# Gathering each edge's source row once, in aligned groups of 1,024 edges, and passing the sums through DRAM

### Which function is being tuned?

```python
def _layer(h, efeat, src, dst, W1, b1, W2, b2, W3, b3):
    m = (h[src] + efeat) @ W1 + b1
    score = jnp.sum(h[dst] * m, axis=-1)
    smax = jax.ops.segment_max(score, dst, num_segments=N_NODES)
    smax = jnp.where(jnp.isfinite(smax), smax, 0.0)
    w = jnp.exp(score - smax[dst])
    denom = jax.ops.segment_sum(w, dst, num_segments=N_NODES)
    wsum = jax.ops.segment_sum(w[:, None] * m, dst, num_segments=N_NODES)
    neigh = wsum / jnp.maximum(denom, 1e-30)[:, None]
    deg = jax.ops.segment_sum(jnp.ones_like(score), dst, num_segments=N_NODES)
    self_msg = jnp.where((deg == 0)[:, None], h @ W3 + b3, h @ W2 + b2)
    x = self_msg + neigh
    return jnp.where(x >= 0, x, x * NEG_SLOPE)

h = _layer(x, edge_attr, src, dst, ...layer 0)
h = _layer(h, edge_attr, src, dst, ...layer 1)
x = _layernorm(x + h)
x = _layernorm(x + hyperbolic_neighbour_sum(x, edge_weight, src, dst))
```

### What was edited?

Edges are cut into 49 aligned groups of 1,024 (the last is shorter), 8 consecutive edges to a partition. For a group SyncE loads source indices and edge features, GpSimd gathers the rows with 8 indirect DMAs of 128 rows, VectorE adds all of it with one instruction in place of one per block, and SyncE writes the 512 KB to a DRAM tensor `g`. A block's window of 192 edges is then read from `g`. The destination indices are read from the input; the interleaved pairs are gone. The flag has one more condition: no block's first edge lies more than 512 behind 128 times its number. For VectorE the groups run 16 blocks ahead, SyncE's writes 15 and its loads for groups 30; a window's read waits until the group of the block 5 further on has landed. The ring for windows has 16 slots, that for groups 4.

```diff
...
 SW = SJ * P
 HG = 4
 UN = 8
+DRIFT = 4
+GT = 8
+GSLOTS = 4
+GROUPS = -(-E // (P * GT))
+TAIL = (E - (GROUPS - 1) * P * GT) // GT
+WIN = 16
 HI, LO = 13, 32
 HC = 28
 XW = 132
...
-                link(nc.vector.tensor_copy(flag[:, :], few[:, 2:3]))
+                if is_dst:
+
+                    link(nc.vector.tensor_tensor(tmp[:, 0:nb], off[:, 0:nb], consts["block_row"][:, 0:nb], ALU.subtract))
+                    link(nc.vector.reduce_max(few[:, 1:2], tmp[:, 0:nb], AX.X))
+                    link(nc.vector.tensor_scalar(few[:, 3:4], few[:, 1:2], float(DRIFT * P), None, ALU.is_le))
+                    link(nc.vector.tensor_tensor(few[:, 2:3], few[:, 2:3], few[:, 3:4], ALU.mult))
+                link(nc.vector.tensor_copy(flag[:, :], few[:, 2:3]))
...
     CB, CQ = 2 * P, 2 * P + 4
     AQ = CQ + P
     AHEAD = 6
+    RING = GSLOTS * GT
+    ADD, PUT, GET = 2 * GT, 2 * GT - 1, 4 * GT - 2
+    LOADED = 4
     ctx = ExitStack()
     with ctx:
         sb = lambda name, shape, dt: ctx.enter_context(nc.sbuf_tensor(f"q{l}_{name}", shape, dt))
...
-        rec = sb("rec", [LANES, UN, 2, 2], I32)
+        rec = sb("rec", [LANES, UN, 2], I32)
+        idx = sb("idx", [P, GSLOTS, GT], I32)
+        hs = sb("hs", [P, GSLOTS, GT, P], F32)
+        eg = sb("eg", [P, GSLOTS, GT, P], F32)
-        hs = sb("hs", [LANES, UN, 2 * P], F32)
-        ev = sb("ev", [LANES, UN, 2 * P], F32)
-        g = sb("g", [LANES, UN, 2 * P], F32)
+        g = sb("g", [LANES, WIN, 2 * P], F32)
...
-        s_rec, s_ev, s_hsa, s_hsb = (ring(n) for n in ("rec", "ev", "hsa", "hsb"))
-        (s_g, s_loc, s_pen, s_T, s_evT, s_A, s_evA, s_S, s_mx, s_M, s_nM, s_exp, s_Wt, s_evW, s_G, s_evG, s_N,
+        s_rec = ring("rec")
+        s_win = [sem(f"win{k}") for k in range(WIN)]
+        s_idx, s_ea, s_hs, s_put = ([sem(f"{n}{k}") for k in range(GSLOTS)] for n in ("idx", "ea", "hs", "put"))
+        (s_added, s_loc, s_pen, s_T, s_evT, s_A, s_evA, s_S, s_mx, s_M, s_nM, s_exp, s_Wt, s_evW, s_G, s_evG, s_N,
-            sem(n) for n in ("g", "loc", "pen", "T", "evT", "A", "evA", "S", "mx", "M", "nM", "exp", "Wt", "evW", "G",
+            sem(n) for n in ("added", "loc", "pen", "T", "evT", "A", "evA", "S", "mx", "M", "nM", "exp", "Wt", "evW", "G",
+        def turns(eng, body, ahead, behind):
+            fast_turns(eng, body, ahead, behind, RING)
+        def group_at(n, ahead):
+            first = n + ahead
+            return first if first.slot % GT == 0 and first.exists() else None
+        def lanes(first):
+            return TAIL if isinstance(first.q, int) and first.number == (GROUPS - 1) * GT else P
+        def edges(table, first):
+            p = lanes(first)
+            return table[bass.ds(first.number * P, p * GT)] if len(table.shape) == 1 else table[bass.ds(first.number * P, p * GT), :]
...
                     if n.exists():
                         begins[n.slot] = sp.value_load(starts[0:1, bass.ds(n.number, 1)], min_val=0, max_val=E - W)
+                def get(first):
+
+                    p, r = lanes(first), first.slot // GT
+                    if first.exists(RING):
+
+                        wait_apart(sp, s_put[r], first.dma_count(1))
+                    sp.dma_start(idx[0:p, r, :], edges(src, first).rearrange("(p c) -> p c", c=GT)).then_inc(s_idx[r], 16)
+                    sp.dma_start(eg[0:p, r, :, :], edges(ea, first).rearrange("(p c) f -> p c f", c=GT)).then_inc(s_ea[r], 16)
+
+                def put(first):
+                    p, r = lanes(first), first.slot // GT
+                    wait_apart(sp, s_added, first.group_count(GT))
+                    sp.dma_start(edges(d["g"], first).rearrange("(p c) f -> p c f", c=GT), eg[0:p, r, :, :]).then_inc(s_put[r], 16)
+
+                def landed(n):
+
+                    last = n + (DRIFT + 1)
+                    if not last.exists():
+                        last = Block_(last.q, (GROUPS - 1) * GT - last.q * RING, RING, NB)
+                    wait_apart(sp, s_put[last.slot // GT], last.dma_count())
+
                 def loads(n):
                     if not n.exists():
                         return
-                    k = n.slot
-                    start = begins[k]
+                    k, v = n.slot % UN, n.slot % WIN
+                    start = begins[n.slot]
                     if n.exists(UN):
-                        sp.wait_ge(s_pen, n.count(1 - UN))
-                        sp.wait_ge(s_g, n.count(1 - UN))
-                    sp.dma_start(rec[:, k, :, :], d["pairs"][bass.ds(start, W), :].rearrange("(p j) t -> p j t", j=2)).then_inc(s_rec[k], 16)
-                    sp.dma_start(ev[:, k, :], ea[bass.ds(start, W), :].rearrange("(p j) f -> p (j f)", j=2)).then_inc(s_ev[k], 16)
+                        wait_apart(sp, s_pen, n.count(1 - UN))
+                    if n.exists(WIN):
+
+                        wait_apart(sp, s_G, n.count(1 - WIN))
+                    sp.dma_start(rec[:, k, :], dst[bass.ds(start, W)].rearrange("(p j) -> p j", j=2)).then_inc(s_rec[k], 16)
+                    landed(n)
+                    sp.dma_start(g[:, v, :], d["g"][bass.ds(start, W), :].rearrange("(p j) f -> p (j f)", j=2)).then_inc(s_win[v], 16)
                 def rows(n):
                     if not n.exists() or n.slot % HG:
                         return
-                    k = n.slot
+                    k = n.slot % UN
                     if n.exists(UN):
                         sp.wait_ge(s_T, n.count(HG - UN))
...
                     if n.slot % HG == 0:
                         for k in range(HG):
                             begin(n + (AHEAD + k))
                     rows(n + 4)
+                    for step, ahead in ((put, PUT), (get, GET)):
+                        first = group_at(n, ahead)
+                        if first:
+                            step(first)
                     loads(n + AHEAD)
                     store(n - 8)
...
                     sp.dma_start(w23[:, 2 * P:2 * P + 1], b1.rearrange("(n o) -> n o", o=1)).then_inc(s_wload, 16)
                     for n, b in enumerate((b1, b2, b3)):
                         sp.dma_start(brow[:, n, :], b.rearrange("(o n) -> o n", o=1).to_broadcast([3, P])).then_inc(s_wload, 16)
-                    fast_turns(sp, body, 8, 8)
+                    turns(sp, body, GET, 8)
                     for k in range(UN // HG):
                         sp.wait_ge(s_st[k], 16 * len(range(HG * k, NB, UN)))
             @block.gpsimd
             def _(pool):
-                def body(last_row, n):
-                    m = n + 2
-                    if not m.exists():
-                        return
-                    k = m.slot
-                    if m.exists(UN):
-
-                        pool.wait_ge(s_g, m.count(1 - UN))
-                    wait_apart(pool, s_rec[k], m.dma_count())
-                    for j, s in enumerate((s_hsa, s_hsb)):
-                        pool.indirect_dma_start(out=hs[:, k, j * P:(j + 1) * P], out_offset=None, in_=hin,
-                                                in_offset=bass.IndirectOffsetOnAxis(ap=rec[:, k, j, 1:2], axis=0),
-                                                bounds_check=last_row, oob_is_err=False).then_inc(s[k], 16)
+                def body(last_row, first):
+                    r = first.slot
+                    p = TAIL if isinstance(first.q, int) and first.number == GROUPS - 1 else P
+                    wait_apart(pool, s_idx[r], first.dma_count())
+                    for c in range(GT):
+                        pool.indirect_dma_start(out=hs[0:p, r, c, :], out_offset=None, in_=hin,
+                                                in_offset=bass.IndirectOffsetOnAxis(ap=idx[0:p, r, c:c + 1], axis=0),
+                                                bounds_check=last_row, oob_is_err=False).then_inc(s_hs[r], 16)
                 with only_if(pool, flag, 1):
                     last_row = pool.to_reg(N - 1)
-                    fast_turns(pool, lambda n: body(last_row, n), 2, 0)
+                    fast_turns(pool, lambda first: body(last_row, first), 0, 0, GSLOTS, GROUPS)
             @block.vector
             def _(dve):
                 V = nc.vector
                 def mask(n):
-                    dve.wait_ge(s_rec[k], n.dma_count())
-                    V.tensor_scalar(loc[:, k, :], rec[:, k, :, 0], block_row[0:LANES, bass.ds(n.number, 1)], None, ALU.subtract).then_inc(s_loc, 1)
+                    dve.wait_ge(s_rec[k], n.dma_count(slots=UN))
+                    V.tensor_scalar(loc[:, k, :], rec[:, k, :], block_row[0:LANES, bass.ds(n.number, 1)], None, ALU.subtract).then_inc(s_loc, 1)
                 def mask_rows(n):
                     dve.wait_ge(s_loc, n.count())
                     for j in range(2):
                         last = V.tensor_scalar(pen[:, k, j, :], iota_h[:, :], loc[:, k, j:j + 1], MASKED, ALU.not_equal, ALU.mult)
                     last.then_inc(s_pen, 1)
-                def add_edges(n):
```

(84 more changed lines are left out.)

1 line of the change is left out of this document (removed).

### Where does the old version spend its time?

The page is one execution under the profiler, slowest core; times in us unless marked ns, Lnnn a source line. Parts: engine busy times, 40 slices in busy tenths (PEclk is TensorE's granted clock), DMA queues, the critical chain, the costliest instruction groups (busy, mean ns, idle before and its releaser), DMA issues. The chain is left out here.

```text
span 3798.0 us, 100003 instructions
## 1 busy us (share of the span) xinstructions
PE 2864.0 (75%) x19966; PEld 2244.1 (59%) x19966; DVE 3049.9 (80%) x16718; ACT 1877.2 (49%) x6500; POOL 2654.7 (70%) x2571
## 2 busy tenths in 40 slices
PE   2999999999997999999999953444442655555652
PEld 1788888888885888888888841111111545554542
DVE  5888888888886888888888877988896486777767
ACT  0666666666664666666666621222221234343444
POOL 1777777777765777777777724766675777777772
PEclk9999999999998999999999975555555677677676
DMA  1444444444443444444444414433331335445454
GB/s 43 119 120 124 124 122 124 122 123 121 124 110 99 124 123 123 123 122 123 122 124 122 124 44 167 136 132 113 119 136 45 76 87 122 111 106 123 108 128 111
DMA packets 603059, 433.75 MB, mean 114 GB/s; under 512 B 184100, under 2 KB 561718, under 8 KB 596746
## 3 DMA queue, kind: packets, MB, share of 16 engines
q1 hardware_dynamic: 521482, 314.55, 29.1%
q0 software_dynamic: 81408, 117.58, 13.1%
HBM read 327.36 MB, written 104.47 MB: 114 GB/s over the span
## 5 line engine op out<-in xcount | busy, mean ns | idle before, releaser
L1140 POOL DMA_INDIRECT q_hs<-in_x_dram,q_rec x782 | 808.5, 1034 | 314.3 <-issue 238.0
L1140 POOL DMA_INDIRECT q_hs<-h,q_rec x782 | 809.0, 1034 | 271.0 <-issue 235.7
L1477 POOL DMA_INDIRECT r_xg<-xtab,r_idx x588 | 625.6, 1064 | 206.7 <-issue 163.3
L1638 PE MATMUL r_p<-r_xg,r_A 128*128 128x128 f32 x2352 | 453.3, 368 | 393.4 <-DVE r_A L1513 389.1
L1638 PEld LDWEIGHTS r_p<-r_xg,r_A 128*128 128x128 f32 x2352 | 411.7, 270 | 435.3 <-DVE r_A L1513 403.4
L1262 ACT COPY q_aq<-q_pA 128x388 f32<-128x388 f32 x782 | 377.0, 482 | 546.3 <-PE q_pA L1312 545.0
L524 POOL DMA_INDIRECT src_sorted<-p_rec,p_pos x392 | 404.8, 1033 | 266.9 <-DVE p_rec L582 184.8
L1178 DVE TENSOR_REDUCE q_mx<-q_pS 128x1 f32<-128x192 f32 x782 | 279.6, 358 | 296.5 <-PE q_pS L1322 291.7
L1310 PE MATMUL q_pA<-q_w,q_hgT 128*128 128x260 f32 x1564 | 495.8, 399 | 0.1
L1340 PE MATMUL q_pG<-q_wT,q_g 96*128 96x128 f32 x3128 | 477.8, 275 | 0.4 <-ACT q_sT L1278 0.4
L1255 ACT COPY q_hgT<-q_pT 128x320 f32<-128x320 f32 x782 | 332.5, 425 | 199.6 <-PE q_pT L1302 192.5
(11 more groups left out here) (250 smaller groups left out, 7329.8 us busy)
## 6 DMA issues: line engine op xcount, KB each, us to landing
q_ev<-in_edge_attr_dram SPq DMA_DIRECT2D x782, 96.0 KB
h<-q_o SPq DMA_DIRECT2D x194, 256.0 KB
xtab<-p_a SPq DMA_DIRECT2D x12, 2112.0 KB
q_hb<-in_x_dram SPq DMA_DIRECT2D x97, 256.0 KB
q_hb<-h SPq DMA_DIRECT2D x97, 256.0 KB
p_a<-in_x_dram SPq DMA_DIRECT2D x12, 2048.0 KB
p_b<-h SPq DMA_DIRECT2D x12, 2048.0 KB
r_z<-xtab SPq DMA_DIRECT2D x12, 2048.0 KB
```

What stands on the lines that cost most here:

```text
L1140: pool.indirect_dma_start(out=hs[:, k, j * P:(j + 1) * P], out_offset=None, in_=hin, in_offset=bass.IndirectOffsetOnAxis(ap=rec[:, k, j, 1 ...
L1477: pool.indirect_dma_start(out=xg[:, k, j, :], out_offset=None, in_=xtab, in_offset=bass.IndirectOffsetOnAxis(ap=idx[:, k, j:j + 1], axis=0 ...
L1638: last = nc.tensor.matmul(pR[k][:, h * P:(h + 1) * P], A[:, k, j, h * P:(h + 1) * P], xg[:, k, j, 0:P], start=(j == 0), stop=(j == SJ - 1))
```

### What were the times without the change?

| what | value |
|---|---|
| time, median of 3 runs | 3791.49 us |
| span of the profiled execution | 3798.0 us |
| PE busy | 2864.0 us (75%) |
| DVE busy | 3049.9 us (80%) |
| ACT busy | 1877.2 us (49%) |
| POOL busy | 2654.7 us (70%) |
| DMA, mean over the span | 114 GB/s, best of 40 slices 167 GB/s |
| the two layers' source gathers (L1140) | 2 x 782, 808.5 and 809.0 us busy |

### What was predicted before the run?

The prediction took TensorE to bound the layers, with the steady part unchanged, and added two later layer starts: 3791 + 50 = 3841 us. It forecast 3838 us, between 3805 and 3868 us.

### Did it help?

Change in run time: +3.0%.

The changed kernel takes 3905.88 us (median of 4 runs, 3896.93 to 3907.69) against 3792.9 us of the kernel before: a ratio of 1.0295, interval 1.0280 to 1.0309, or 113 us more. The forecast was 47 us more, and the time lies outside its range.

The account below looks back on a forecast made before the run.

Parts of the forecast that it names:

- inside the layers TensorE sets the pace: In both layers, TensorE was taken as busy for all 700 us from 300 to 1000 us, 261 blocks of 2.68 us.
- less work for GpSimd and VectorE buys nothing: In the layers, gathers falling from 782 to 392 and VectorE's cheaper add were both claimed off the path.
- the later starts: At each layer's start, the first block was to come some 25 us later behind 16 gathers, twice: 50 us.
- the 3 us for a write to land: At each layer's start, a group's write of 512 KB was counted before the read, about 3 us at 167 GB/s.
- The 2 us for sorting: In sorting, a few short VectorE instructions were to change, 2 us.
- the steady part, 782 blocks of 2.68 us, stays as it is: Inside the layers, 782 blocks of 2.68 us were to stay unchanged, as the change takes nothing off TensorE.
- a transfer of 512 KB at full rate: For a group's write, 512 KB was costed at the best slice's 167 GB/s, about 3 us.

### Why the prediction missed

**Right: inside the layers TensorE sets the pace, and less work for GpSimd and VectorE buys nothing.** With gathers halved (GpSimd busy 257 us in place of 540 in 700 us) and the add cheaper (39 us in place of 108), undisturbed stretches run as before, TensorE busy 70.00 of 70 us.

**Right in sum, in part by luck: the later starts.** The forecast was 25 us a layer, because SyncE issues the write of the second group, which waits for 16 gathers, ahead of the first block's read. Measured: 25.3 and 23.6 us. The start of the second layer in the changed kernel's timeline shows each step:

```profile
1202.48 1.01 POOL L1191 DMA_INDIRECT q_hs<-h,q_idx  x1 [114.53 <-DMA q_idx<-in_src_dram]
...
1214.51 1.22 DVE L1221 TENSOR_TENSOR q_eg<-q_hs,q_eg 128x1024 f32<-128x1024 f32 x1 [6.97 <-DMA q_hs<-h,q_idx]
...
1215.83 0.34 SPq L1110 DMA_DIRECT2D g<-q_eg  x1
...
1224.84 1.27 DVE L1221 TENSOR_TENSOR q_eg<-q_hs,q_eg 128x1024 f32<-128x1024 f32 x1 [9.10 <-DMA q_hs<-h,q_idx]
...
1226.18 0.35 SPq L1110 DMA_DIRECT2D g<-q_eg  x1
...
1228.59 0.34 SPq L1132 DMA_DIRECT2D q_g<-g  x1
...
1232.23 0.41 SPq L1144 DMA_DIRECT2D q_hb<-h  x1
...
1235.58 0.45 PE L1350 MATMUL q_pT<-ident,q_hb 128*128 128x128 f32 x1 [33.94 <-DMA q_hb<-h]
```

First gather at 1202.48, second group's add at 1224.84, its write at 1226.18, only then the first read, then the load of the blocks' own node rows (`q_hb`), for which TensorE waits last, and its first block at 1235.58: 33.1 us after the first gather. In the kernel before the same load was waited for last, 5.4 us after the first gather (1161.16):

```profile
1166.52 0.45 PE L1300 MATMUL q_pT<-ident,q_hb 128*128 128x128 f32 x1 [7.93 <-DMA q_hb<-h]
```

So the order in SyncE's queue was right, and the gathers were sized well: 16 took 22.1 us where two had taken 2.2. With groups of 512 edges, where 12 or 8 gathers stand ahead, TensorE's first instruction comes 27.6 and 22.8 us after the first gather in place of 33.1, some 1.3 us for each gather. But the path grew by 27.7 us, not 25, and some 4 us came back elsewhere: the first gather follows the first layer's last matmul 2.0 us sooner, and the first block itself runs 2.2 us shorter. Nor are the 3 us for a write to land on this path, as the block needs the first group's write, out since 1215.83; reads and the load of node rows, issued behind the second write, take their place. The 2 us for sorting were named but stand in no sum (3791 + 50 = 3841 us); the first layer's first gather came at 80.5 us in place of 81.2.

**Wrong: "the steady part, 782 blocks of 2.68 us, stays as it is".** The prediction let nothing but the starts of the layers change, yet the two layers took 68.8 us more between their first and last blocks. This step failed, and it failed twice, on things that are not in any engine's work.

*The length of the loop, some 45 us.* The prediction costed operations and looked at no loop. Four slots of 8 blocks make the smallest repeating pattern 32 blocks, and the code of a turn grew with it: VectorE's records between two branches went from 167 to 567, SyncE's from 108 to 519. Both then stand still at each of the 8 returns, SyncE for 3.0 us, VectorE for 2.5 to 3.2 us and in the second layer for 2.1 us once more; the slack of VectorE takes up only a part. TensorE, with 873 records, and ScalarE, with 294, show no such stall, nor does any engine where the loop ends and the branch is not taken. The kernel before with nothing but its loops unrolled to 32 blocks became 39 us slower, with 95 packets of instructions from 300 to 1000 us where there were none. So the longer loop alone brings the stalls and the fetching. What a return costs is not settled by length: with 2 slots, which make bodies of 16 blocks, the changed kernel took 3881.92 us, 24 us less, and VectorE, with 288 records a turn, stalled at every return in the first layer and at none in the second. That the place of the code decides this was not tried.

The Trainium skill, "Runtime: NRT & Kernel Launch", section "Instruction fetch mechanics", says that an engine holds two pages of 256 instructions (TensorE four times as many) and that "a taken branch whose target isn't in the current 2-page window forces a DMA fetch of the target page before execution can continue". The stalls behind the branch at 567 and 519 records, the packets and TensorE's freedom from them agree; the stalls at 288 records are not explained by the count alone.

*The last group, 24 us.* The prediction took every group for a transfer of 512 KB at full rate. The last one has 848 edges, which 8 to a partition makes 106 partitions. Its load took until 1084.63 us from 1070.59, where one of 128 partitions took 3.6 us. A store of finished blocks issued 2.7 us behind it needed until 1086.32 from 1073.33 to land: 14 of the 16 steps of its semaphore came by 1075.78, the last two only after the load's. VectorE stood 8.9 us for a free output buffer, and 8.5 us in the second layer. With that group's load and write cut into 96 and 10 partitions, and its gathers made 128 rows wide, the wait vanished and the kernel took 3881.85 us, 24.0 us less; load, write and gathers were not taken apart. A small load issued at 1071.19, ahead of the group's first gather (1072.98), lacked its last two steps until 1084.02 and 1085.03 as well, so the load of 106 partitions held these transfers up and not the gathers.

The Trainium skill, "DMA: Bandwidth & Descriptors", section "Why a DMA increments its semaphore by 16 and not by 1", states that the number of DMA engines is the largest up to 16 that divides the slowest dimension of both sides, which makes 2 of 106 and 16 of 96. The two late steps of the load's semaphore, and of those behind it, agree.

**The main cause** of the 105 us between the two profiled spans: later starts of the layers 48.9 us, stalls at the returns of longer loops 45.1, the last group 23.7, and 13.1 us back in the stages after the layers. (Loops: what the two layers still cost with the last group cut, 6.8 and 38.3; last group: what that cut took off.) With bodies of 16 blocks and the last group cut the kernel took 3856.59 us, 49.3 us less, and its second layer ran as long as before (0.2 us less), so nothing else is lost there. The work that the change removed was off the path and paid for none of it.

Open: the 13 us back after the layers, which the change does not touch. All runs show 9 to 17 us of it, also the kernel before with longer loops alone (10.2), so the groups are not needed for it. All are measured against the same execution of the kernel before, whose span, 3798.0 us, was some 7 us over that of its median run, so a part of it may be that one execution; the position of the later code may be another, but that was not tried.

### What carries over to other kernels?

When a change lengthens a ring of buffers that the code addresses by constants, count what that does to the loop body: bodies of 32 blocks in place of 8 brought stalls at each return, 1 to 5 us a return here. Idle time marked "issue" right behind the branch and packets in the profile's instruction queue show it; look there before an engine is blamed. Look at the last, odd-sized piece of a tiling as its own case: 106 partitions in one transfer held up what was issued behind it for some 10 us, and 96 and 10 did not. A stage that must fill before the first block is paid once per layer, so keep the second group's gathers and write out of the way of the first block's read; that order was not tried here.

### What did the runs show that was not expected?

- A 16-block loop, written alike for both layers, moved 78 packets of instructions in 700 us of the first layer and 9 in 800 us of the second, and took 17 us more there and 37 us less here than loops of 32; why the layers differ is not shown.
- A gather of 106 rows took 1.60 us on GpSimd, of 128 rows 1.00 us, and in groups of 512 edges one of 84 rows 1.00 us too.
- With groups of 512 edges a write of 256 KB that the next read had to see landed cost SyncE only 2.2 us at the longest, 79.2 us in 700 us, and VectorE 148.7 us, waiting for stores that stand behind it in the same queue; with the adds 4 blocks further ahead SyncE's wait was gone, and VectorE's was 74.7 us.
